# State-space mixer and expert layers on one core: phase products on ScalarE, Toeplitz loads in halves, the second 512 tokens in pairs

### Which function is being tuned?

```python
t = jnp.arange(length, dtype=jnp.float32)
vand = jnp.exp(dtA[:, :, None] * t)
K = 2.0 * jnp.einsum('dn,dnl->dl', C, vand).real
...
y = jnp.fft.irfft(x_f * k_f[None], n=n_fft)[:, :, :Ll]      # causal convolution of x with K
y = jax.nn.gelu(jnp.transpose(y, (0, 2, 1)), approximate=False)
return y @ W.T + b
...
h = jax.nn.gelu(jnp.einsum('etd,edf->etf', tokens, w1) + b1[:, None, :])
y = jnp.einsum('etf,efd->etd', h, w2) + b2[:, None, :]
...
x = x + _layernorm(_L0_attn_ref(_layernorm(x, axis=-1), ...), axis=-1)
x = x + _layernorm(_L0_ffn_ref(_layernorm(x, axis=-1), ...), axis=-1)
```

### What was edited?

1. For groups 3 to 7 the product of position and frequency is made on ScalarE, as 8 activations of 128x64 per group, behind the sines of the group before; VectorE makes it for groups 0 to 2 as before. 2. A group's Toeplitz load is two loads of 1 MB with a semaphore each, the float32 half first, and `within` does that half first for all four outputs, then the split half. 3. The last group's kernel values stand where those of the other groups stand (behind its first transposes). The clock-keeping matmuls behind group 6 go, those behind group 7 are 5 in place of 8, and those ahead of the second stage's first `turn_h` 25 in place of 20. 4. Window 1 of the second stage makes its residual, statistics and normalisation in two pairs of tiles.

```diff
+        ON_ACT = 3
+        def phased(g):
+            return 3 * g + 3 - max(0, g + 1 - ON_ACT)
...
-                src = bass.AP(io["kpad"].tensor, g * (GC * 2 * P), [[1, P], [2 * P, GC], [1, P]])
-                sp.dma_start(toeps_full[g % 2], src).then_inc(toep_in[g % 2], 16)
+                for h in (1, 0):
+                    src = bass.AP(io["kpad"].tensor, (g * GC + h * HC) * 2 * P, [[1, P], [2 * P, HC], [1, P]])
+                    sp.dma_start(toeps_full[g % 2][:, h * HC:h * HC + HC], src).then_inc(toep_in[g % 2][h], 16)
...
+            def turn_counts(g):
+                act.wait_ge(frac_step, phased(g - 1))
+                for q in range(GQ):
+                    act.activation(turns[:, q], tcol, ACT.Copy, scale=freq[:, g * GQ + q:g * GQ + q + 1]).then_inc(counted, 1)
...
             trigonometry(2)
+            turn_counts(ON_ACT)
             for g in range(G + 1):
...
                 if there(g + 3):
                     trigonometry(g + 3)
+                if there(g + 4):
+                    turn_counts(g + 4)
                 if there(g):
                     act.activation(warm[:, g + 1:g + 2], warm[:, 0:1], ACT.Gelu)
...
-                pe.wait_ge(toep_in[g % 2], 16 * (g // 2) + 16)
-                pe.wait_ge(x_lo, g + 1)
+                pe.wait_ge(toep_in[g % 2][1], 16 * (g // 2) + 16)
                 for j in range(J):
                     if g >= 1:
                         pe.wait_ge(gelu_done, J * g - J + j + 1)
+                    for q in range(HQ, GQ):
+                        pe.matmul(psY[:, j, q], toeps_full[g % 2][:, J * q + j], xn[:, g * GC + J * q + j],
+                                  start=(q == HQ), stop=False, skip_group_check=True)
+                pe.wait_ge(toep_in[g % 2][0], 16 * (g // 2) + 16)
+                pe.wait_ge(x_lo, g + 1)
+                for j in range(J):
                     for q in range(HQ):
-                        for n, (tk, xk) in enumerate(TERMS):
+                        for tk, xk in TERMS:
                             last = pe.matmul(psY[:, j, q], toeps[g % 2][:, J * q + j, :, tk], xg[:, g % 2, xk, J * q + j],
-                                             start=(q == 0 and n == 0), stop=False, skip_group_check=True)
-                    for q in range(HQ, GQ):
-                        last = pe.matmul(psY[:, j, q], toeps_full[g % 2][:, J * q + j], xn[:, g * GC + J * q + j],
-                                         start=False, stop=False, skip_group_check=True)
+                                             start=False, stop=False, skip_group_check=True)
                 last.then_inc(toep_used, 1)
...
-                    if i == 0 and 1 <= g < G - 1:
+                    if i == 0 and g >= 1:
                         kernel_values(g)
...
-                    if g + 1 == G - 1:
-                        kernel_values(g + 1)
                     turned_states(g + 1)
                 within(g)
                 between(g)
-                if g >= G - 2:
-                    keep_clock(3 if g == G - 2 else 8)
+            keep_clock(5)
...
-                tt(turns[:], tcol.unsqueeze(1).broadcast_to([P, GQ, HT]),
-                   freq[:, group(g)].unsqueeze(2).broadcast_to([P, GQ, HT]), ALU.mult).then_inc(frac_step, 1)
-                dve.wait_ge(frac_step, 3 * g + 1)
+                if g < ON_ACT:
+                    tt(turns[:], tcol.unsqueeze(1).broadcast_to([P, GQ, HT]),
+                       freq[:, group(g)].unsqueeze(2).broadcast_to([P, GQ, HT]), ALU.mult).then_inc(frac_step, 1)
+                    dve.wait_ge(frac_step, 3 * g + 1)
+                else:
+                    dve.wait_ge(counted, GQ * (g - ON_ACT) + GQ)
+                    dve.wait_ge(frac_step, 3 * ON_ACT + 2 * (g - ON_ACT))
                 ts(im[:], turns[:], MAGIC, None, ALU.add).then_inc(frac_step, 1)
...
             power(NA, 1)
-            power(NX, 1)
-            scaled_mean(NX, 1)
+            for r in range(PAIRS):
+                power(NX, 1, r)
+                scaled_mean(NX, 1, r)
...
                 hidden(0, 0, 3)
-                normalise_x1(1, 1, (0, 1))
+                normalise_x1(1, 1, (0, 1), 0)
                 hidden(0, 0, 4)
-                normalise_x1(1, 1, (2, 3))
+                normalise_x1(1, 1, (2, 3), 1)
...
-            keep_clock(20)
+            keep_clock(25)
             turn_h(0, 0)
...
                 lower(0, 0, 0)
-                add_z(1, 1)
+                residual(1, 1, 0)
                 lower(0, 0, 1)
-                x1_stats(1, 1)
+                residual(1, 1, 1)
                 lower(0, 0, 2)
```

More of the change, by code:

```diff
@@ L156, in mixer @@
         k_done, k_hi, k_lo, k_stored, toep_in, toep_used = (
-            sem("k_done"), sem("k_hi"), sem("k_lo"), sem("k_stored"), [sem("toep_in0"), sem("toep_in1")], sem("toep_used"))
+            sem("k_done"), sem("k_hi"), sem("k_lo"), sem("k_stored"), [[sem(f"toep_in{k}{h}") for h in range(2)] for k in range(2)], sem("toep_used"))
         turned, tin_ready, z_ready, scale_step, rec_step, y_ready, gelu_done = (
@@ L160, in mixer @@
             sem("gelu_done"))
+        counted = sem("counted")
         SCALE_STEPS, REC_STEPS, TRIG_STEPS, MAG_STEPS = 6, 3 * (C - 2), 5, 7
@@ L325, in _ @@
         def _(act):
+            def turn_counts(g):
+                act.wait_ge(frac_step, phased(g - 1))
+                for q in range(GQ):
+                    act.activation(turns[:, q], tcol, ACT.Copy, scale=freq[:, g * GQ + q:g * GQ + q + 1]).then_inc(counted, 1)
             def trigonometry(g):
-                act.wait_ge(frac_step, 3 * g + 3)
+                act.wait_ge(frac_step, phased(g))
                 if g >= 1:
@@ L592, in phases @@
                 if g >= 1:
-                    dve.wait_ge(frac_step, 3 * g)
+                    dve.wait_ge(frac_step, phased(g - 1))
                     dve.wait_ge(trig_step, TRIG_STEPS * g)
-                tt(turns[:], tcol.unsqueeze(1).broadcast_to([P, GQ, HT]),
-                   freq[:, group(g)].unsqueeze(2).broadcast_to([P, GQ, HT]), ALU.mult).then_inc(frac_step, 1)
-                dve.wait_ge(frac_step, 3 * g + 1)
+                if g < ON_ACT:
[5 more added lines that the diff above has]
+                    dve.wait_ge(frac_step, 3 * ON_ACT + 2 * (g - ON_ACT))
                 ts(im[:], turns[:], MAGIC, None, ALU.add).then_inc(frac_step, 1)
-                dve.wait_ge(frac_step, 3 * g + 2)
+                dve.wait_ge(frac_step, phased(g) - 1)
                 stt(out=im[:], in0=im[:], scalar=MAGIC, in1=turns[:], op0=ALU.subtract,
@@ L880, in turn_of @@
                 return s + 1 if r is None else s + 1 + r
-            return 1 + r if r is not None else s + 2
+            if isinstance(s, int) and s == 0:
+                return 1 + r
+            if n == NA:
+                return s + 2
+            return s + 2 + r if r is not None else s + 3
         def known(s, least):
@@ L1006, in normalise, with normalise_x1 @@
                                    bias=nmr[:, n, t:t + 1]).then_inc(ln_done[n], 1)
-            def normalise_x1(s, k, tiles):
-                normalise(NX, s, tiles, hin, xres[:, k])
+            def normalise_x1(s, k, tiles, r=None):
+                normalise(NX, s, tiles, hin, xres[:, k], r)
             def upper_h(s, k, r):
```

### What does the profiler show before the change?

One profiled execution on the slowest core, in us unless ns is written; L12 is line 12 of the kernel. 1 busy time (PEld: TensorE's weight loads), 2 busy tenths in 40 slices (PEclk: granted clock), 3 DMA queues, 4 the chain that ended last, 5 costly groups with the idle time before them and its releaser, 6 DMA issues.

```text
span 628.2 us, 15190 instructions
## 1 busy us (share of the span) xinstructions
PE 545.4 (87%) x6067; PEld 413.3 (66%) x6067; DVE 513.0 (82%) x1245; ACT 402.7 (64%) x676; POOL 150.7 (24%) x205
## 2 busy tenths in 40 slices
PE   2105199999999879999999999999999999999995
PEld 1004188888887546777777777777777777776674
DVE  4998999999984878778878878888888888888455
ACT  2779457777335376766767676676676766767652
POOL 1798422220000212222022121130212212212101
PEclk9655689999999999999999999999999999999998
DMA  6900425545595411122232223204313323100112
GB/s 219 349 27 1 112 68 135 138 133 142 140 258 192 170 34 52 50 102 75 103 101 68 77 87 116 76 33 135 110 34 101 90 87 103 43 9 26 34 35 68
DMA packets 71938, 61.76 MB, mean 98 GB/s; under 512 B 1920, under 2 KB 69696, under 8 KB 71872
## 3 DMA queue, kind: packets, MB, share of 16 engines
q1 hardware_dynamic: 71872, 60.83, 31.4%
HBM read 52.17 MB, written 8.65 MB: 97 GB/s over the span
## 4 chain that ended last, share of the span: by engine, by line
PE 61%; DVE 4%; ACT 1%; POOL 1%; issue 0%; DVEq 0%; POOLq 0%
PE ps_f L1186 25%; PE ps_a L1169 25%; PE ps_z L1148 6%; PE ps_yT L1137 2%; PE ps_hT L1158 2%; POOL rstd_c L963 1%; DVE xres L1309 1%; DVE stats_c L1315 1%; ACT big L1005 1%; DVE hT L1345 0%; DVE stats_c L1275 0%; DVE zproj L1269 0%; DVE big L1288 0%; ACT a L1022 0%; DVE big L1341 0%
## 5 line engine op out<-in xcount | busy, mean ns | idle before, releaser
L1186 PE MATMUL ps_f<-big,a 128*128 128x256 f16 x1536 | 187.3, 273 | 0.0
L1169 PE MATMUL ps_a<-hT,big 128*128 128x512 f16 x768 | 186.2, 379 | 0.1
L1186 PEld LDWEIGHTS ps_f<-big,a 128*128 128x128 f16 x1536 | 150.9, 98 | 28.3
L1022 ACT ACTIVATE a<-ps_a,b_now 128x512 f16<-128x512 f32 x128 | 88.0, 687 | 121.1 <-PE ps_a L1169 120.6
L1350 DVE TENSOR_TENSOR a<-big,a 128x512 f16<-128x512 f32 x128 | 87.1, 689 | 72.2 <-ACT big L1025 71.8
L963 POOL TENSOR_TENSOR rstd_c<-var,minus_half_c 128x4 f32<-128x4 f32 (+1 forms) x51 | 61.8, 1211 | 336.3 <-DVE var L1257 336.3
L1169 PEld LDWEIGHTS ps_a<-hT,big 128*128 128x128 f16 x768 | 75.0, 98 | 64.5 <-DVE hT L1345 0.4
L1025 ACT ACTIVATE big<-ps_a,b_now 128x512 f32<-128x512 f32 x128 | 87.2, 681 | 0.0
L442 PE MATMUL psT<-constants,tab 128*128 128x128 f32 x96 | 19.0, 330 | 52.7 <-DVE tab L613 43.2
L442 PEld LDWEIGHTS psT<-constants,tab 128*128 128x128 f32 x96 | 12.1, 163 | 57.3 <-DVE tab L613 43.9
L1148 PE MATMUL ps_z<-wp,yT 128*128 128x256 f16 x384 | 47.2, 273 | 1.1 <-DVE zproj L1269 0.6
(11 more groups left out here) (194 smaller groups left out, 866.3 us busy)
## 6 DMA issues: line engine op xcount, KB each, us to landing
big<-in_L_ffn_w_dram SPq DMA_DIRECT2D x16, 1024.0 KB, 5.2
big<-in_L_attn_x_dram SPq DMA_DIRECT2D x8, 1024.0 KB, 12.1
big<-kpad SPq DMA_DIRECT2D x4, 2048.0 KB, 10.2
temps<-kpad SPq DMA_DIRECT2D x4, 2048.0 KB, 10.2
trig<-in_L_attn_x_dram SPq DMA_DIRECT2D x16, 512.0 KB, 5.4
out_dram<-big SPq DMA_DIRECT2D x15, 512.0 KB, 2.9
b<-in_L_ffn_b_dram SPq DMA_DIRECT2D x8, 128.0 KB, 4.6
kpad<-big SPq DMA_DIRECT2D x32, 4.0 KB
```

What stands on the lines that cost most here:

```text
L1022: act.activation(a16[:, k % 2, 0, f], ps_a[:, f % A_BANKS], ACT.Gelu_apprx_tanh, scale=1.0 / W_SCALE, bias=b)
L1169: last = pe.matmul(ps_a[:, f % A_BANKS], w1[k // 2][:, wk, h, f * P:(f + 1) * P], hT[:, k % 2, xk, h].rearrange("p t n -> p (t n)"), start ...
L1186: last = pe.matmul(ps_f[:, r, t], a16[:, k % 2, ak, f, tokens], w2[k // 2][:, wk, f], start=(t == 0 and f == 0 and n == 0), stop=(t == 1 a ...
```

### What were the times without the change?

| what | before |
|---|---|
| time, median of 3 runs | 630.85 us (629.99 to 642.33) |
| time of the profiled execution, and its span | 630.11 us, 628.2 us |
| TensorE busy | 545.4 us (87%) |
| VectorE busy | 513.0 us (82%) |
| ScalarE busy | 402.7 us (64%) |
| GpSimd busy | 150.7 us (24%) |
| stretch 95 to 170 us: TensorE, VectorE, ScalarE busy | 70.12, 71.56, 52.36 us of 75 us |
| stretch 235 to 628 us: TensorE, VectorE, ScalarE busy | 385.78, 311.05, 261.55 us of 393 us |
| granted TensorE clock: 0 to 62, 62 to 95, 95 to 170 us | 0.67, 0.79, 1.00 |

### Faster or slower?

The edit hardly moved the run time (+0.48%).

| what | before | after |
|---|---|---|
| time, median of 16 runs each | 631.88 us | 634.47 us (631.75 to 638.17) |
| ratio after to before | | 1.0048, 95% interval 1.0032 to 1.0064 |
| span of the profiled execution | 628.2 us | 631.3 us |
| mean granted TensorE clock in it | 0.953 | 0.947 |

The kernel became slower: by about 3.0 us going by the ratio, by 2.6 us between the medians. Ratios, and the table of spans and clocks further down, leave out executions that took over 1.5% longer than the fastest of their kernel. Following TensorE through both traces shows where the time goes; each line is the start of the same piece of work, except that group 7 starts with its kernel values before and with its transposes after.

A forecast was written before the change was run, and what follows sets the result against it. TensorE was taken to bound the mixer: its own work, 15.25 us a group, plus Toeplitz waits. Mixer terms -2.4 + 1.9 + 0.6 - 0.1 gave 0.0 us, the second stage about 1.8 us back; forecast 628.6 us, 626.2 to 631.2.

The forecast's parts named there:

- Three matmuls fewer only uncover the wait for Gelu: 0.1 us.: Mixer, ahead of the last group: three clock-keeping matmuls fewer only uncover the wait for Gelu, counted as -0.1 us.
- The waits for Toeplitz loads and small gaps go: 2.4 us.: Mixer: with loads in halves the first half arrives in time, so four waits, about 1.9 us, and small gaps go: -2.4 us.
- Eight products on ScalarE ahead of the first copy: 1.9 us.: Mixer start: the first eight products precede the copy TensorE awaits at 79.60 us, moving the whole chain by 1.9 us.
- The last group's kernel values behind its first transposes: 0.6 us later.: Mixer, last group: ScalarE still takes the kernel values first, so the wait at 175.42 us ends about 0.6 us later.
- Window 1 of the second stage in pairs: 1.8 us back.: Second stage: power over two tiles starts some 2 us earlier; about 1.8 of TensorE's 3.06 us wait goes, and stays gained.
- The five clock-keeping matmuls more: Second stage: the five added matmuls fall into a TensorE wait of 1.84 us.
- The way to the other side: Longer idle at 77 us lowers TensorE's clock longer, pairs' gain lost behind low-part subtractions: near 632.5 us; no own chance given.

### Why was the prediction wrong?

The main cause: the change took away three clock-keeping matmuls (0.82 us) that had filled TensorE's wait for the Gelu ahead of the last group. Now TensorE is idle for 0.76 us there, and the granted clock falls from 1.00 (2.4 GHz) to 0.50 (1.2 GHz). The last group's Toeplitz products took 8.29 us in place of 5.19 us, 3.1 us more. That is as much as the whole difference of the two traced spans (628.2 and 631.3 us); the other gains and losses nearly cancel. With only the three matmuls put back the kernel took 630.46 us, ratio to the kernel before 0.9985 (0.9958 to 1.0011), against 634.47 us and 1.0048 (1.0032 to 1.0064) for the change as a whole. The intervals of the two ratios do not touch. The forecast was 628.6 us, faster than before, with a range that ended at 631.2 us.

The granted clock shows two levels in all these traces, 1.00 and 0.50. The Trainium skill ("TensorE: Matmul & The Clock Gate", section "What's actually happening") says that a gate passes half or all of the pulses and that TensorE's recent activity decides which; the traces agree on the two levels.

Step by step, as the prediction put it (its terms add up to 1.8 us less than before, 629.05 us from 630.85; no term stands for the other 0.45 us of the forecast):

- **"Three matmuls fewer only uncover the wait for Gelu: 0.1 us."** This step failed. The wait was sized rightly (0.76 us for 0.82 us of matmuls), but what happens to the clock behind it was left out. That cost 3.1 us in the first trace of the changed kernel and 4.9 us in a second one, in which the clock stayed at 0.50 for 13.7 us and the carried states were slow too. Putting the three matmuls back gained about 4.0 us between the medians.
- **The waits for Toeplitz loads and small gaps go: 2.4 us.** Right in kind, too large. No load is waited for after (1.89 us before, in four waits), but from the start of group 2 to the start of group 7 only 1.3 us came back (78.88 us became 77.58 us). TensorE waits for nothing that the profile shows for 2.0 us in this stretch, 1.14 us at once, where it was 0.8 us before.
- **Eight products on ScalarE ahead of the first copy: 1.9 us.** Mechanism right, a little small. They take 2.00 us, the wait for the copy grows by 1.90 us (from 2.26 to 4.16 us) and group 2 starts 2.34 us later, with the clock at 0.50 until about 87 us and not 84 us. The Trainium skill ("VectorE: DVE Perf Modes", section "The TRN2 errata — SBUF-src ops pay a fixed extra latency per instruction") lists 224 cycles and one per element for ScalarE at 1.2 GHz, an estimated 240 ns for 64 elements; the trace agrees, 2.00 us / 8 = 250 ns. With the three matmuls put back and the product of group 3 on VectorE again, the kernel took 627.49 us (ratio 0.9934), against 630.46 us with the matmuls alone.
- **The last group's kernel values behind its first transposes: 0.6 us later.** Right: the wait became 1.33 us from 0.76 us.
- **Window 1 of the second stage in pairs: 1.8 us back.** Right in kind: the wait of 3.06 us became 1.03 us, although the power over two tiles took 1.08 us and not 0.89 us. By the first product of layer 2, 1.4 us were left (from 4.46 us late to 3.07 us late), since TensorE now waits for VectorE 0.41 us and 0.22 us a little behind. The five clock-keeping matmuls more cost nothing, as forecast: the wait of 1.84 us behind them became 0.77 us.
- **The way to the other side** to a slower kernel was a lower clock, but placed at 77 us, with the gain of the pairs lost as well, and given 632.5 us. The clock there cost about 0.4 us (2.34 us in place of 1.90 us), and most of the pairs' gain stayed. So the rival had the right kind of cause at the wrong place, and the measured 634.47 us lies beyond it as well.

What stays open: in all three traces of the changed kernel without the three matmuls (one of them with the last group's kernel values put ahead again) the clock fell behind the 0.76 us wait, and in both traces with the matmuls put back it did not fall there. In both traces of the kernel before without its three matmuls the same 0.76 us wait was followed by no fall. That kernel was slower all the same (ratio 1.0136), and its second trace was 8 us longer than its first, with about 17 us at 0.50 behind a 0.94 us wait for a Toeplitz load in group 3. So the wait is shown to matter in the changed kernel, and not to be enough everywhere: other waits as long or longer passed, such as one of 0.86 us in the kernel before and one of 1.33 us in the changed one. In the kernel before, half-precision and float32 products alternate behind the wait; in the changed kernel 32 float32 products come first. Whether this new order has a part in the fall was not tried. What else decides was not found.

### What carries over to other kernels?

A filler of matmuls in a wait looks free to remove when the wait is as long as the filler; here it bought the clock of the work behind it, so price the next several microseconds at half clock before taking such a filler out. When work moves to an engine with idle time, look at what stands next in that engine's order: in the changed kernel the eight small products were hidden in every group but the first, and there TensorE was already waiting for that engine. With that first group back on VectorE, those of group 5 showed instead: TensorE waited 0.99 us for the copy behind them. Compare the mean granted clock over many executions, because a fall comes in some and not in others, and one trace may show the wrong one.

### What did the runs show of the hardware that was not expected?

- Waits of 0.76 to 0.94 us, with TensorE busy on both sides, were followed by stretches at 0.50 of some 3.4, 6.8, 13.7 and 17 us; a wait of 0.77 us with no shown releaser by one of some 6.8 us. The fall came 0.8 to 2.7 us behind the end of the wait, with TensorE busy again.
- Other such waits passed. The same 0.76 us wait passed twice without a fall, 0.86 us for a Toeplitz load passed in the kernel before, 1.14 us with no shown releaser passed in the changed kernel, and waits of 1.33 us or 1.34 us between 173 and 177 us passed in all four traces that had one. Even the 3.06 us wait in the second stage passed in one trace and was followed by about 3.4 us at 0.50 in two.
- The clock stayed at 0.50 for up to 17 us while TensorE's busy share was near full (10.00 of 10.00 us in one stretch), so being busy again does not always bring it back at once.
